# A graph convolution on one core: node features instead of edge counts as the matmul weights, for a turn's four dense groups at once

**Profiler page.** The page is one execution under the profiler, slowest core; times in us unless marked ns, Lnnn a source line. Parts: engine busy times, 40 slices in busy tenths (PEclk is TensorE's granted clock), DMA queues, the critical chain, the costliest instruction groups (busy, mean ns, idle before and its releaser), DMA issues. The chain is left out here.

```text
span 7984.7 us, 168547 instructions
## 1 busy us (share of the span) xinstructions
PE 6675.8 (84%) x53406; PEld 5424.5 (68%) x53407; DVE 4413.9 (55%) x5989; ACT 2287.7 (29%) x3783; POOL 5629.0 (70%) x5903
## 2 busy tenths in 40 slices
PE   6999999788887898976888878888877878887886
PEld 4777776687886887875666656666656666666664
DVE  7888885322223222236656656656566666666666
ACT  6888885000000000002222222222322222222223
POOL 5666663677776777766777777777477777777774
PEclk9999999899888888887988989988888899899897
DMA  6666665777777777763222222222222222222222
GB/s 210 244 251 248 245 250 172 253 277 269 288 273 262 270 274 273 292 218 103 71 69 68 71 69 68 68 73 68 81 65 73 68 68 73 65 76 68 66 72 72
DMA packets 409730, 1226.49 MB, mean 154 GB/s; under 512 B 119675, under 2 KB 212947, under 8 KB 360990
## 3 DMA queue, kind: packets, MB, share of 16 engines
q1 hardware_dynamic: 207943, 741.50, 25.8%
q0 software_dynamic: 188528, 235.73, 12.3%
q10 hardware_dynamic: 13160, 248.08, 7.8%
HBM read 943.27 MB, written 281.57 MB: 153 GB/s over the span
## 5 line engine op out<-in xcount | busy, mean ns | idle before, releaser
L2118 POOL DMA_INDIRECT data<-q_rows,idx x3328 | 3170.3, 953 | 1120.5 <-issue 990.8
L984 POOL DMA_INDIRECT data<-h_parts,idx x2508 | 2413.2, 962 | 1054.0 <-issue 902.1
L1120 PE MATMUL p_z<-hs,adj 128*128 128x192 bf16 x22442 | 2121.8, 252 | 70.4 <-issue 64.6
L1120 PEld LDWEIGHTS p_z<-hs,adj 128*128 128x128 bf16 x22442 | 1949.9, 101 | 327.7 <-issue 132.9
L2257 ACT COPY back<-p_back 128x1024 f32<-128x1024 f32 x418 | 423.3, 1013 | 2373.2 <-PE p_back L2144 2373.2
L2328 DVE TENSOR_TENSOR_SCAN run<-reset,run,p_turn 128x1024 f32<-128x1024 bf16 x416 | 974.1, 2341 | 149.2 <-PE p_turn L2191 144.8
L1277 ACT CAST adj<-p_count 128x1012 bf16<-128x1012 f32 x836 | 920.2, 1101 | 147.9 <-PE p_count L1106 124.3
L2150 PE MATMUL part<-hot,t 128*128 128x128 f32 x6688 | 915.5, 296 | 44.7 <-issue 44.7
L580 DVE TENSOR_TENSOR hot<-p_ramp,ends 128x2048 f32<-128x2048 f32 x416 | 949.6, 2283 | 0.2
L2150 PEld LDWEIGHTS part<-hot,t 128*128 128x128 f32 x6688 | 883.5, 213 | 45.3 <-issue 45.3
L2155 PE MATMUL part<-hot,back 128*128 128x128 f32 x6688 | 815.1, 275 | 0.0
(11 more groups left out here) (363 smaller groups left out, 6143.7 us busy)
## 6 DMA issues: line engine op xcount, KB each, us to landing
adj<-counted SPq DMA_DIRECT2D x304, 1568.0 KB
counted<-adj ACTq DMA_DIRECT2D x76, 3136.0 KB
reset<-flags SPq DMA_DIRECT2D x208, 512.0 KB
data<-q_rows,idx POOLq DMA_INDIRECT x3328
data<-h_parts,idx POOLq DMA_INDIRECT x2508
feat<-in_ea_blocks SPq DMA_DIRECT2D x208, 128.0 KB
ea<-in_ea_cols SPq DMA_DIRECT2D x154, 88.0 KB
rden<-node_rows SPq DMA_DIRECT2D x50, 256.0 KB
```

Source lines behind the costliest of these rows:

```text
L984: pool.indirect_dma_start(out=data[:, p % HELD, j, 0:PARTS], out_offset=None, in_=table[:, :], in_offset=bass.IndirectOffsetOnAxis(ap=idx[ ...
L1120: mm = pe.matmul(p_z[:, 0:PARTS], adj[:, (q + LAG) % 2, hi, :], hs[:, hi, :], start=(hi == 0), stop=(hi == BLOCKS - 1))
L2118: pool.indirect_dma_start(out=data[:, r, j, :], out_offset=None, in_=q_rows[:, :], in_offset=bass.IndirectOffsetOnAxis(ap=idx[:, r, j:j + ...
```

**Starting point.**

- time, median of 3 runs: 7988.67 us (7981.26 to 7993.33)
- profiled execution: its time, its span: 7986.42 us, 7984.7 us
- TensorE matmul busy: 6675.8 us (84%)
- TensorE weight load busy (overlaps): 5424.5 us (68%)
- GpSimd busy: 5629.0 us (70%)
- VectorE busy: 4413.9 us (55%)
- ScalarE busy: 2287.7 us (29%)
- mean granted TensorE clock: 0.901 of full

**Reference program.**

```python
def conv(h, W, b):
    m = jnp.concatenate([h[dst], h[src], edge_attr], axis=1) @ W + b
    return jax.ops.segment_sum(m, dst, num_segments=n_nodes)
h = jax.nn.relu(conv(x, W1, b1))
h = jax.nn.relu(conv(h, W2, b2))
return conv(h, W3, b3)
```

**Patch.** In convolutions two and three, the operands change sides: for each of the 98 source blocks, the features are the weights (128 columns for the first two pieces, 64 for the third) and the counts of all four dense groups of the turn stream past, 4 x 121 = 484 columns at once. So one accumulation runs through the whole turn, cut into four quarters of 24 or 25 blocks that stand where the four dense groups stood. The counts are brought in 14 chunks of seven blocks (four groups each) through a ring of seven, in place of halves of one group. The sums come out with features on the partitions; once per turn VectorE adds the three pieces (`sum_pieces`), TensorE transposes the four groups' sums, VectorE copies them, and TensorE moves them to their places (`settle`); VectorE adds four windows to `acc`. The first tables are no longer loaded at the end of the pass before. `turn` for a P group now comes behind the next quarter. Convolution one keeps its code.

```diff
     PACED = (3, 6, 9)
-    PACES = (32, 64, 80)
+    QUARTER = lambda q: range(q * BLOCKS // NQ, (q + 1) * BLOCKS // NQ)
+    PACES = (8, 15, 19)
+    HC, RING, WS = 7, 7, GC * WIN
+    CHUNKS = BLOCKS // HC
+    assert CHUNKS * HC == BLOCKS and CHUNKS == 2 * RING
+    ring = adj[:, :, :, :].rearrange("p b h n -> p (b h n)").rearrange("p (r g h n) -> p r g h n", r=RING, g=NQ, h=HC)
...
-        zs = sb("zs", [P, D])
+        if first:
+            zs = sb("zs", [P, D])
+            to_window = sb("to_window", [P, P])
+        else:
+            z_t = sb("z_t", [D, NQ * WS])
+            z_rows = sb("z_rows", [P, NQ, D])
+            to_window = sb("to_window", [P, NQ, P])
         far_zs = sb("far_zs", [P, PARTS])
...
+        p_high, p_low = p_count[:, 0, 0, 0:NQ * WS], p_count[0:D, 0, 1, 0:NQ * WS]
+        p_rows = p_count[:, 1, 0, 0:NQ * D].rearrange("p (q f) -> p q f", q=NQ)
+        p_places = p_count[0:D, 1, 1, :].rearrange("p (q n) -> p q n", q=NQ)
...
-            def bring(to, of, half):
-
-                sp.dma_start(adj[:, to, half * HALF:(half + 1) * HALF, :].rearrange("p h n -> p (h n)"),
-                             counted[of].rearrange("a p n -> (a p) n")[:, half * HALF * P:(half + 1) * HALF * P])\
-                  .then_inc(s_load[to][half], 16)
-
-            def bring_next(k, q):
-
-                for half in (0, 1):
-                    if half:
-                        sp.wait_ge(s_z, k * NQ + (q + 2))
-                    else:
-                        sp.wait_ge(s_mid, k * NQ + (q + 1))
-                    gate(sp)
-                    if not isinstance(k, int) or q + 2 < NQ:
-                        bring(q % 2, bass.ds(k * NQ + (q + 2), 1), half)
-                    elif q + 2 == NQ and not last:
-                        bring(0, slice(0, 1), half)
+            def bring(k, c):
+
+                of = counted[bass.ds(k * NQ, NQ)].rearrange("g p n -> p g n")
+                sp.dma_start(ring[:, c % RING].rearrange("p g h n -> p g (h n)"), of[:, :, c * HC * P:(c + 1) * HC * P])\
+                  .then_inc(s_chunk[c % RING], 16)
+
+            def bring_next(k, c):
+
+                sp.wait_ge(s_used, k * CHUNKS + (c + 1))
+                gate(sp)
+                if c < RING:
+                    bring(k, c + RING)
+                elif not isinstance(k, int):
+                    bring(k + 1, c - RING)
...
             def turn(k):
+                for c in range(0 if first else CHUNKS):
+                    bring_next(k, c)
...
-                    elif pos in POS_E:
-                        bring_next(k, POS_E.index(pos))
                 if not first:
                     finished_quads(sp, quads_of(sp, chip.quads, k - 1), store)
 
             if not first:
-                for half in (0, 1):
-                    bring(1, slice(1, 2), half)
+                for c in range(RING):
+                    bring(0, c)
...
-                sp.wait_ge(s_z, KT * NQ + 1)
-                sp.wait_ge(s_kept[0], 16 + 16 * (NE // 2))
-                for half in (0, 1):
-                    bring(0, slice(0, 1), half)
...
-            if not last:
-                for half in (0, 1):
-                    sp.wait_ge(s_load[0][half], 16 if first else 16 * (NE // 2) + 16)
...
-                    if i == 0 and first:
+                    if i == 0:
                         pe.wait_ge(s_dense_added, k * NQ + (q + 1))
                         pe.wait_ge(s_adj, k * EM + (q * GC + 2))
                         pe.wait_ge(s_adj_end, k * (2 * NQ) + (2 * q + 1))
                         gate(pe)
                     for hi in range(i * BLOCKS // GC, (i + 1) * BLOCKS // GC):
-                        if not first and hi % HALF == 0:
-                            pe.wait_ge(s_load[q % 2][hi // HALF], k * (8 * NQ) + 16 * (q // 2 + 1))
-                            gate(pe)
-                        if layer > 1 and hi % HS_PIECE == 0:
-                            pe.wait_ge(s_hs[hi // HS_PIECE], 16)
                         mm = pe.matmul(p_z[:, 0:PARTS], adj[:, (q + LAG) % 2, hi, :], hs[:, hi, :],
                                        start=(hi == 0), stop=(hi == BLOCKS - 1))
-                        if not first and hi == HALF - 1:
-                            mm.then_inc(s_mid, 1)
-                        if not first and hi in PACES:
-                            mm.then_inc(s_pace, 1)
                     if i in between:
                         between[i]()
                 mm.then_inc(s_z, 1)
+
+            def dense_quarter(k, q):
+                if q == 0:
+                    pe.wait_ge(s_zs, k + 1)
+                    gate(pe)
+                for hi in QUARTER(q):
+                    c, h = hi // HC, hi % HC
+                    if h == 0:
+                        pe.wait_ge(s_chunk[c % RING], k * 32 + 16 * (c // RING + 1))
+                        gate(pe)
+                    if layer > 1 and hi % HS_PIECE == 0:
+                        pe.wait_ge(s_hs[hi // HS_PIECE], 16)
+                    counts = ring[:, c % RING, :, h, 0:WS]
+                    start, stop = hi == 0, hi == BLOCKS - 1
+                    pe.matmul(p_high, hs[:, hi, 0:2 * D], counts, start=start, stop=stop)
+                    mm = pe.matmul(p_low, hs[:, hi, 2 * D:], counts, start=start, stop=stop)
+                    if h == HC - 1:
+                        mm.then_inc(s_used, 1)
+                    elif hi - QUARTER(q)[0] in PACES:
+                        mm.then_inc(s_pace, 1)
+
+            def settle(k):
+
+                pe.wait_ge(s_zs, k + 2)
+                pe.wait_ge(s_z_rows, k + 1)
+                gate(pe)
+                for q in range(NQ):
+                    t = pe.transpose(p_rows[0:WS, q, :], z_t[:, q * WS:(q + 1) * WS], chip.ident[0:D, 0:D])
+                t.then_inc(s_z_back, 1)
+                pe.wait_ge(s_z_rows, k + 2)
+                pe.wait_ge(s_to_window, k * NQ + NQ)
+                pe.wait_ge(s_dense_added, k * NQ + 1)
+                gate(pe)
+                for q in range(NQ):
+                    pe.matmul(p_places[:, q, :], z_rows[0:WS, q, :], to_window[0:WS, q, :], start=True, stop=True)\
+                      .then_inc(s_dense, 1)
 
             def scatter(k, q, added):
                 pe.wait_ge(s_zs, k * NQ + (q + 1))
                 pe.wait_ge(s_to_window, k * NQ + (q + 1))
                 pe.wait_ge(s_dense_added, k * NQ + (q + 1))
-                if not first:
-                    pe.wait_ge(s_nodes, k + (2 if q == NQ - 1 else 1))
-                    pe.wait_ge(s_added, added)
                 gate(pe)
                 mm = pe.matmul(p_moved, zs[:, :], to_window[:, :], start=True, stop=True)
...
                 for pos in range(TURN):
                     if pos in POS_P:
                         def banks_read():
-                            pe.wait_ge(s_zs, k * NQ + NQ)
-                            pe.wait_ge(s_dense_added, k * NQ + NQ)
                             pe.wait_ge(s_added, k * H + (nth[pos] + 1))
                             gate(pe)
 
@@ -1216,20 +1242,19 @@
                                 scatter(k, q, None)
                         else:
                             by_window(k, pos, POS_P.index(pos))
-                        if not first:
-                            for q in done_with(pos):
-                                scatter(k, q, k * H + (nth[pos] + 1 + BEFORE))
-
                         if pos == POS_P[-1] and not first:
+                            settle(k)
                             turn(k, pos)
+                    elif first:
+                        between = {}
+                        between[1] = lambda pos=pos: turn(k, pos - 1)
+                        between[2] = lambda pos=pos: by_window(k, pos, None)
+                        between[5] = lambda pos=pos: turn(k, pos)
+                        dense(k, POS_E.index(pos), between=between)
                     else:
-                        between = {}
-                        if pos - 1 in POS_P or first:
-                            between[1] = lambda pos=pos: turn(k, pos - 1)
-                        if first:
-                            between[2] = lambda pos=pos: by_window(k, pos, None)
-                            between[5] = lambda pos=pos: turn(k, pos)
-                        dense(k, POS_E.index(pos), between=between)
+                        dense_quarter(k, POS_E.index(pos))
+                        if pos - 1 in POS_P:
+                            turn(k, pos - 1)
...
+            def sum_pieces(k):
+
+                v.wait_ge(s_used, k * CHUNKS + CHUNKS)
+                v.wait_ge(s_z_back, k + 1)
+                v.tensor_copy(z_t[:, :], p_high[D:2 * D, :]).then_inc(s_z_half, 1)
+                v.wait_ge(s_z_half, 2 * k + 1)
+                v.tensor_tensor(z_t[:, :], z_t[:, :], p_high[0:D, :], ALU.add).then_inc(s_z_half, 1)
+                v.wait_ge(s_z_half, 2 * k + 2)
```

(44 more changed lines are left out.)

**Predicted.** TensorE, at 52.2 + 4.8 = 57.0 us per turn, was to replace GpSimd (54.9 us) as the bound: +1.2 us per turn over 38 turns, +45 us, giving 8030 us, range 7950 to 8140.

**After the run.** Change in run time: +11.7%.

The changed kernel takes 8916.9 us (median of 8 runs, 8907.77 to 8926.18) against 7981.56 us for the kernel before on the same chips: the ratio is 1.117, 95% interval 1.116 to 1.118, so it is 935 us slower. Convolution one and the two PNA layers, whose code is unchanged, take what they took: the last layers' gathers run from 3621.8 to 7883.6 us before and from 4553.8 to 8812.1 us after, 4262 and 4258 us; convolution two's first dense matmul begins at 1439.4 us before and at 1437.6 us after. All of the loss lies in convolutions two and three.

A forecast was written before the change was run, and what follows sets the result against it.

The forecast's parts named there:

- the price of the new matmuls: Convolutions two and three: 196 matmuls of 484 columns per turn at 207 ns, 40.6 us, against 35.8 us removed: +4.8 us.
- TensorE as the new bound: Convolutions two and three: TensorE needs 57.0 us per turn, above GpSimd's 54.9: +1.2 us per turn, 38 turns, +45 us.
- two estimates from neighbouring rows: Each 484-column matmul: 230 ns at the window's 91 ns per 192 columns, or 193 ns at 0.40 ns per column.
- GpSimd was the bound before: Convolutions two and three: 44 gathers per turn, each busy 948 ns with about 300 ns of issue, hence 54.9 us.
- its waits for gathers: TensorE loses 3.6 us per turn waiting for gathered rows; without that wait it needs about 52.2 us.
- The start without a chunk brought ahead: The first chunks are no longer brought during the pass before; no size was given.
- The settling once per turn: On TensorE, about 3.6 us per turn with its transposes, cancelling the four moves of sums removed, 3.7 us.
- The upper range: Up to 8140 us, stretched for tight DMA: count transfers in 1,792-byte pieces want some 80%, plus 14% for gathers.
- longer streams: Dense matmuls on TensorE: longer streams with fewer interruptions should hold the higher clock longer, hence 207 ns taken.

**Why the prediction was wrong.**

**Main cause, shown.** The kernel is 935 us slower because its two dense matmuls per block use the array in two shapes, 128x128 for the first two pieces and 128x64 for the third, and alternate. At each change of shape the next weights are not loaded while the stream runs; the load of 0.10 us follows it, and a matmul comes every 0.318 us in place of 0.206. With the third piece's weights widened to 128 columns (VectorE picks the pieces up accordingly, the streams stay as they are), the changed kernel took 8074.2 us against 8916.9: 843 of the 935 us are this. With both shapes kept, but grouped in sevens, it took 8215.86 us, so the price is one of the change, about 0.11 us, and not of the narrow weights. With the counts read as one contiguous run it took 8905.6 us, so it isn't their strides either.

The Trainium skill states in "TensorEngine Tiling (Array Packing)", Key Properties, that a change of tiling mode, not merely of the tile, drains the engine. The traces agree in that the next load waits for the stream to end, at 0.11 us for each change. The Trainium skill's page "TensorE: Matmul & The Clock Gate", Part 2, says that TensorE pulls a weight load ahead of matmuls in flight when the row groups don't conflict or the load goes to the background buffer; the traces agree that loads run ahead as long as the shape stays (a load of 98 ns in a period of 91 ns in the kernel before), and show none across a change of it (0.22 us of waiting before every load).

**The step that failed** is the price of the new matmuls. I forecast 8030 us, 45 us more, with TensorE as the new bound; the direction came true, the size did not. I took 207 ns for each of the 196 per turn, between 193 and 230 ns, two estimates from neighbouring rows, so 40.6 us and +4.8 us per turn. Both rows were of streams whose weights all had one shape, and I scaled them by columns alone. At 0.318 us the 196 take 62.3 us, +26.5 us over the 35.8 us of the 392 matmuls that they replace. The higher of the two, 230 ns, was therefore no bound at all: the diff shows weights of 128 columns beside weights of 64, and I priced both alike, by the 484 columns that stream past, with no term for the change from one to the other.

**The rest of the sum held, but for the ends of the convolutions.**
- GpSimd was the bound before, at 54.9 us per turn, and TensorE needed about 52.2 us without its waits for gathers. With the measured price, 52.2 + 26.5 = 78.7 us; a turn of convolution two took 78.6 us, one of convolution three 79.6 ((4477.9 - 3045.66)/18). That the first agrees to 0.1 us is closer than the sum can promise: the granted clock rose as well. TensorE took over as the bound, as forecast, and GpSimd now waits for it: 255 of 800 us on matmuls.
- 207 ns is what the matmuls cost in one shape (0.206 us at the full clock with the wide weights). The forecast of 8030 us was in effect one for that kernel, which took 8074.2 us: 18 turns at 56.5 us in convolution two and at 57.5 us in convolution three ((3647.56 - 2613.15)/18, timed from VectorE's copy of the sums in the first turn to that in the last) against 55.8 and 55.5 before, 49 us of the 89 that it is slower; the forecast had 57.0 us.
- The start without a chunk brought ahead, for which the forecast had no cost, brought no longer wait: ahead of its first dense matmul of convolution three TensorE sat idle 30.4 us before, 27.1 us in the changed kernel and 27.6 us with the wide weights. Yet from the last turn of convolution two to the first of convolution three it is 82.9 us before and 103.3 us with the wide weights (125.0 us in the changed kernel, whose turns are longer anyway): some 20 us outside that wait that the forecast left out. Their cause was not tried.
- The settling once per turn took 4.1 us of TensorE against the 3.7 us of the four moves that it replaced, where the forecast let the two cancel at about 3.6 us; it was not tried alone.

**What was feared and didn't happen.** The upper range was stretched for transfers that might become tight. The transfers in pieces of 1,792 bytes run at 20.3 GB/s per engine in place of 23.7, but use 50% of the DMA time at the new pace, and the dense matmuls waited for them once in the whole kernel, 27.1 us at the start of convolution three. With the wide weights, where a turn is nearly as short as before, their queue takes 66.9% of the DMA time beside 14.0% for the gathers (1700 to 2300 us), where the forecast feared some 80% beside 14%; TensorE keeps its 0.206 us, and apart from the start of convolution three it waited for counts once, 2.7 us.

**The clock is not the cause.** The mean granted clock rose, from 0.901 before to 0.914 after and 0.913 with the wide weights. The forecast had expected as much of longer streams; that they are the reason was not tried. The matmuls at 0.318 us stand in a stretch whose granted clock is 1.00 (2000 to 2020 us), the higher of the two levels, and so do those at 0.206 us with the wide weights (1904 to 1907 us) and in groups of seven (1943 to 1952 us).

**What to carry to other kernels.**

Before pricing a stream of matmuls by its columns, look at the shapes of neighbouring weights: 128 beside 64 columns made two array shapes here, and every change of shape laid the next weight load bare, 0.11 us per matmul of 0.206. Filling the narrow weights up to 128 columns (with a second copy of a piece) cost no time in the stream, a matmul every 0.206 us with either width, and removed nine tenths of the loss; grouping the matmuls by shape removed three quarters (701 of 935 us). In this profile the sign was a weight load that sat idle "on issue" for about one stream's length before each of its instructions, while the matmuls looked busy without a gap: TensorE read 97 to 98% busy in these stretches, and a third of each dense matmul's period (0.11 of 0.318 us) was exposed loading.

**What was not expected of the hardware.**

The smaller weight load was not the shorter one: 64 columns took 106 to 107 ns and 128 columns 96 to 97 ns. In one shape both are hidden behind 484 columns: a matmul came every 0.206 us with wide weights and, in runs of seven, with narrow ones. Reading the counts as one contiguous run, in place of four runs of 242 bytes that lie 1,792 bytes apart, gained next to nothing in the changed kernel: 8905.6 against 8916.9 us, one run.
